# Transposes of a chosen GNN tile in one block ahead of its sums, and weight blocks transposed by fours

**Trace summary.** One profiled execution on the slowest core, in us unless ns is written; L12 is line 12 of the kernel. 1 busy time (PEld: TensorE's weight loads), 2 busy tenths in 40 slices (PEclk: granted clock), 3 DMA queues, 4 the chain that ended last, 5 costly groups with the idle time before them and its releaser, 6 DMA issues.

```text
span 1324.9 us, 20410 instructions
## 1 busy us (share of the span) xinstructions
PE 1239.1 (94%) x6004; PEld 966.9 (73%) x6005; DVE 703.5 (53%) x1921; ACT 438.6 (33%) x785; POOL 232.6 (18%) x286
## 2 busy tenths in 40 slices
PE   4999988989999999999999998799999999999994
PEld 3554455777788887888788877587788888888883
DVE  6778864547453364246333524575554455447552
ACT  3233314245243243224322323322342243225331
POOL 2000010006003102310332023216411111110111
PEclk9999998989999999999999999799999999999998
DMA  9600000163434415442544154118653255337522
GB/s 352 240 1 1 0 33 0 49 208 115 137 123 109 140 53 167 101 126 68 149 103 139 48 175 105 54 25 267 192 172 65 56 143 139 60 58 230 141 48 32
DMA packets 72212, 146.63 MB, mean 111 GB/s; under 512 B 11826, under 2 KB 12560, under 8 KB 72148
## 3 DMA queue, kind: packets, MB, share of 16 engines
q1 hardware_dynamic: 54468, 99.41, 21.6%
q0 software_dynamic: 17680, 46.43, 15.9%
HBM read 87.15 MB, written 58.67 MB: 110 GB/s over the span
## 4 chain that ended last, share of the span: by engine, by line
PE 57%; DMA 7%; DVE 5%; issue 3%; POOL 2%; ACT 1%; DVEq 0%; SPq 0%; POOLq 0%; ACTq 0%
PE B L1992 19%; PE B L1844 16%; PE B L1851 7%; PE B L1775 5%; PE B L1928 3%; DMA arow<-counts,idxA 2%; PE B L1875 2%; DMA xg<-slots 2%; DMA out_rows<-y,y_tok 1%; PE B L1973 1%; POOL slots L716 1%; PE B L2034 1%; PE B L1613 1%; PE B L1868 1%; PE B L1915 0%
## 5 line engine op out<-in xcount | busy, mean ns | idle before, releaser
L1992 PE MATMUL B<-GUWH,xtH 128*128 (+1 forms) x344 | 142.8, 415 | 0.8 <-DVE xtL L1431 0.8
L1992 PE MATMUL B<-GUWH,xtL 128*128 (+1 forms) x344 | 134.6, 391 | 0.0
L1992 PE MATMUL B<-GUWL,xtH 128*128 (+1 forms) x344 | 133.9, 389 | 0.0
L723 POOL DMA_INDIRECT out_rows<-y,y_tok x44 | 68.8, 1564 | 362.5 <-ACT y L967 352.9
L1775 PE MATMUL B<-GH,conv 128*128 128x512 f32 x210 | 82.2, 392 | 3.0 <-ACT conv L850 3.0
L1120 DVE TENSOR_SCALAR key<-iota_key,keyT,neg_win 128x320 bf16<-128x320 int16 x240 | 84.9, 354 | 0.0
L1775 PE MATMUL B<-GL,conv 128*128 128x512 f32 x210 | 81.9, 390 | 0.0
L844 ACT ACTIVATE hsXH<-XT 128x512 fp32r<-128x512 f32 x40 | 25.2, 631 | 161.1 <-PE B L1844 159.2
L1992 PE MATMUL B<-DNWH,htH 128*128 x176 | 75.0, 426 | 1.7 <-DVE htL L1431 1.7
L1992 PEld LDWEIGHTS B<-GUWH,xtL 128*128 128x128 f32 x344 | 64.5, 188 | 14.0
L967 ACT ACTIVATE y<-B,y_gate 128x512 f32<-128x512 f32 x44 | 30.3, 689 | 132.2 <-DVEq L1461 106.0
(11 more groups left out here) (374 smaller groups left out, 2791.9 us busy)
## 6 DMA issues: line engine op xcount, KB each, us to landing
raw<-in_L_ffn_expert_gate_up SPq DMA_DIRECT2D x16, 1024.0 KB, 5.2
slots<-fill SPq DMA_DIRECT2D x5, 2112.0 KB, 19.8
hidden<-tr SPq DMA_DIRECT2D x40, 256.0 KB, 2.0
xg<-slots SPq DMA_DIRECT2D x34, 264.0 KB, 2.7
raw<-in_L_ffn_expert_down SPq DMA_DIRECT2D x8, 1024.0 KB, 5.8
counts<-astage SPq DMA_DIRECT2D x10, 648.0 KB, 3.2
W1R<-in_L_gnn_Wr SPq DMA_DIRECT2D x4, 1024.0 KB, 6.1
W1R<-in_L_gnn_Wl SPq DMA_DIRECT2D x4, 1024.0 KB, 8.3
```

The source lines that it names most:

```text
L723: pool.indirect_dma_start(out=out, out_offset=bass.IndirectOffsetOnAxis(ap=y_tok[:, 0:1], axis=0), in_=y[:, :], in_offset=None, compute_op ...
L1992: last = pe.matmul(bank, rows[a][:, k, :], weights[b](k), start=k == 0 and n == 0, stop=k == KD - 1 and n == 2)
```

**Old kernel.**

| what | before |
|---|---|
| median of 3 runs | 1320.65 us (1320.34 to 1321.92) |
| profiled execution | 1326.99 us, span 1324.9 us |
| PE (TensorE) busy | 1239.1 us, 94% of the span, granted clock 0.983 |
| DVE, ACT, POOL busy | 53%, 33%, 18% |
| PE idle before the transposes of counts, ended by the load of `arow` | 4.4 us in 5 waits |
| PE idle before the sums, ended by ACT's `conv` | 3.0 us in 4 waits |
| PE idle before a product, ended by DVE's `owtL` | 1.8 us in 3 waits |
| start to start of matmuls of one kind in a feed-forward tile | 0.228 us |
| start to start of "three matmuls and a weight block" in such a tile | 1.13 us |

**Computes.**

```python
def sage_conv(h, W_l, b_l, W_r):
    aggr = segment_sum(h[src], dst, num_segments=n) * inv_deg
    return aggr @ W_l + b_l + h @ W_r
for e in range(4):                       # GNN experts
    h = x
    for l in range(2):
        h = relu(sage_conv(h, Wl[e, l], bl[e, l], Wr[e, l]))
    expert_outs.append(h)                # each node keeps its top 2, weighted
...
combined = einsum('td,efd->tef', xf, expert_gate_up)     # feed-forward, 16 experts
hidden = silu(gate) * up
expert_out = einsum('tef,edf->ted', hidden, expert_down) # top 3 per token, gated
```

**Change tried.** In the GNN stage a tile g now begins with the transposes of counts g+1, of `own` g-1 and of `agr` g-1 (18 in one block); then come its 20 sums, then both products of g-1. At the start of the next expert the eight transposes of the last tile stand ahead of the first layer's first tile. ACT and DVE follow that order, and DVE saves the meta columns ahead of its copy of the counts. After the last tile two shared weight blocks are transposed ahead of the last products. In the feed-forward stage the weight blocks are transposed four at a time, behind the gate, the up and the down product. GpSimd's and SyncE's programs are as before.

```diff
@@ -74,7 +74,7 @@
 GCOL, SCOL, TCOL = D, D + 4, D + 8
 WB = GU // P + D // P
 RB = 4
-PREP_BANKS = (3, 4, 6, 7)
+PREP_BANKS = (6, 7, 3, 4)
 PRING = len(PREP_BANKS)
 SHARED_APART = 3
 DUMP = N
@@ -881,31 +881,32 @@
         act.sem_inc(S["ag2_s"], 1)
         act.wait_ge(S["gm_slots"], 1)
-        def own_high(g):
+        def rows_back(g):
+
             act.wait_ge(S["owt_pe"], g + 2)
             act.activation(owt[0][:, :, :], bank4(4), ACT.Relu).then_inc(S["owt_h"], 1)
+            act.wait_ge(S["agt_pe"], g + 1)
+            act.activation(agt[0][:, :, :], bank4(3), ACT.Copy).then_inc(S["agt_h"], 1)
         def chosen_tile(g, first):
+            if not first:
+                rows_back(g - 1)
             act.wait_ge(S["ag2_pe"], g + 1)
             act.wait_ge(S["meta_ok"], g + 1)
             act.activation(agr[:, :], B[2][:, :], ACT.Copy, scale=metas[0][:, 0:1]).then_inc(S["ag2_s"], 1)
             counts_high(g + 1)
-            if not first:
-                own_high(g - 1)
-            act.wait_ge(S["agt_pe"], g + 1)
-            act.activation(agt[0][:, :, :], bank4(3), ACT.Copy).then_inc(S["agt_h"], 1)
         count = tile_counter(act, "act_chosen")
         for e in range(GE):
             for i in range(NT):
                 u = e * NT + i
+                if e > 0 and i == 0:
+                    rows_back(tiles_before(act, count, e) - 1)
                 if u + 2 < GE * NT:
                     rows_high(u + 2)
                 act.wait_ge(S["t_done"], u + 1)
                 act.activation(GH[:, i, :], tr[i % 2][:, :], ACT.Relu).then_inc(S["gh_done"], 1)
-                if e > 0 and i == 0:
-                    own_high(tiles_before(act, count, e) - 1)
                 for k in W2_AFTER.get(i, ()):
                     w2_high(e, k)
                 if i == NT - 3 and e == 0:
@@ -917,7 +918,7 @@
                     w1_high(e + 1, k)
             chosen_tiles(act, count, e, n, chosen_tile, next_weights)
-        own_high(tiles_before(act, count, GE) - 1)
+        rows_back(tiles_before(act, count, GE) - 1)
         for q in range(WB):
             act.wait_ge(S["prep_pe"], q + 1)
@@ -981,17 +982,15 @@
                     act.activation(dest.rearrange("p o k n -> p (o k) n"), bank4(PREP_BANKS[q % PRING]),
                                    ACT.Copy).then_inc(S["prep_h"], 1)
-            blocks(0, 1, 2)
             act.wait_ge(S["gate_pe"], g + 1)
             act.activation(sig[:, :], B[0][:, :], ACT.Sigmoid).then_inc(S["sig_done"], 1)
-            blocks(3, 4, 5, 6, 7)
+            blocks(0, 1, 2, 3, 4, 5, 6, 7)
             xt_high(g + 2)
             rows(g)
-            blocks(8)
+            blocks(8, 9, 10, 11)
             act.wait_ge(S["h_tpe"], g + 1)
             act.activation(ht[0][:, :, :], bank4(2), ACT.Copy).then_inc(S["ht_h"], 1)
-            blocks(9, 10, 11)
             act.reg_add(tile_no, tile_no, 1)
         experts(act, tile)
@@ -1361,11 +1360,13 @@
                     last = rest(conv_low[:, a:a + n, :], bank.rearrange("p (a n) -> p a n", n=P), conv[:, a:a + n, :])
                 last.then_inc(S["cv_l"], 1)
-        def own_low(g):
+        def rows_rest(g):
             dve.wait_ge(S["owt_h"], g + 1)
             dve.scalar_tensor_tensor(owt[1][:, :, :], bank4(4), 0.0, owt[0][:, :, :].bitcast(F32),
                                      op0=ALU.max, op1=ALU.subtract).then_inc(S["owt_l"], 1)
+            dve.wait_ge(S["agt_h"], g + 1)
+            rest(agt[1][:, :, :], bank4(3), agt[0][:, :, :]).then_inc(S["agt_l"], 1)
         def epilogue(g, e, meta_at):
@@ -1381,6 +1382,8 @@
             _, n = tiles_of(dve, e)
             for i in range(NT):
                 u = e * NT + i
+                if e > 0 and i == 0:
+                    rows_rest(tiles_before(dve, count, e) - 1)
                 dve.wait_ge(S["l1_pe"], u + 1)
                 if i == 0:
                     dve.wait_ge(S["b1_in"], 16 * (e + 1))
@@ -1394,7 +1397,6 @@
                 dve.scalar_tensor_tensor(GL[:, i, :], tr[i % 2][:, :], 0.0, GH[:, i, :].bitcast(F32),
                                          op0=ALU.max, op1=ALU.subtract).then_inc(S["gl_done"], 1)
                 if e > 0 and i == 0:
-                    own_low(tiles_before(dve, count, e) - 1)
                     epilogue(tiles_before(dve, count, e) - 1, e - 1, 1)
                 for k in W2_AFTER.get(i, ()):
                     w2_low(e, k)
@@ -1403,7 +1405,8 @@
             def chosen_tile(g, first):
-                counts_rest(g + 1)
+                if not first:
+                    rows_rest(g - 1)
                 dve.tensor_copy(metas[2][:, :], metas[1][:, :]).then_inc(S["g_chain"], 1)
                 dve.wait_ge(S["g_chain"], g * 2 + 1)
                 dve.tensor_copy(metas[1][:, :], metas[0][:, :]).then_inc(S["g_chain"], 1)
@@ -1411,10 +1414,7 @@
                 dve.wait_ge(S["ag2_s"], g + 2)
                 dve.wait_ge(S["ar_in"], g * 16 + 32)
                 dve.tensor_copy(metas[0][:, :], arow[:, INV:AROW]).then_inc(S["meta_ok"], 1)
-                if not first:
-                    own_low(g - 1)
-                dve.wait_ge(S["agt_h"], g + 1)
-                rest(agt[1][:, :, :], bank4(3), agt[0][:, :, :]).then_inc(S["agt_l"], 1)
+                counts_rest(g + 1)
                 if not first:
                     epilogue(g - 1, e, 2)
                     dve.wait_ge(S["ep_done"], g)
@@ -1424,7 +1424,7 @@
                     w1_low(e + 1, k)
             chosen_tiles(dve, count, e, n, chosen_tile, next_weights)
-        own_low(tiles_before(dve, count, GE) - 1)
+        rows_rest(tiles_before(dve, count, GE) - 1)
         epilogue(tiles_before(dve, count, GE) - 1, GE - 1, 1)
         def low_part(dest_l, dest_h, bank, done_sem):
@@ -1485,14 +1485,13 @@
                     low_part(pair[1], pair[0], bank4(PREP_BANKS[q % PRING]), "prep_l")
-            blocks(0, 1, 2)
             dve.wait_ge(S["sig_done"], g + 1)
             dve.tensor_tensor(ug[:, :], sig[:, :], B[0][:, :], ALU.mult).then_inc(S["t_chain"], 1)
-            blocks(3, 4, 5, 6)
+            blocks(0, 1, 2, 3)
             dve.wait_ge(S["t_chain"], g * STEPS + STEPS)
             dve.wait_ge(S["up_pe"], g + 1)
             dve.tensor_tensor(hid[:, :], ug[:, :], B[1][:, :], ALU.mult).then_inc(S["hid_done"], 1)
-            blocks(7)
+            blocks(4, 5, 6, 7)
             dve.wait_ge(S["xt_h"], g + 2)
             low_part(xt[1][:, :, :], xt[0][:, :, :], bank4(2), "xt_l")
@@ -1868,6 +1866,12 @@
                 last = pe.transpose(B[4][:, cols(k)], own[:, cols(k)], ident[:, :])
             last.then_inc(S["owt_pe"], 1)
+        def sum_transposed(g):
+            pe.wait_ge(S["ag2_s"], g + 2)
+            for k in range(KD):
+                last = pe.transpose(B[3][:, cols(k)], agr[:, cols(k)], ident[:, :])
+            last.then_inc(S["agt_pe"], 1)
+
         def counts_back(g):
             pe.wait_ge(S["ar_in"], g * 16 + 16)
             for a in range(NT):
@@ -1879,9 +1883,11 @@
         for e in range(GE):
             _, n = tiles_of(pe, e)
             for i in range(NT):
+                if i == 0 and e > 0:
+                    own_transposed(tiles_before(pe, count, e) - 1)
+                    sum_transposed(tiles_before(pe, count, e) - 1)
                 first_layer(e, i)
                 if i == 0 and e > 0:
-                    own_transposed(tiles_before(pe, count, e) - 1)
                     summed_product(tiles_before(pe, count, e) - 1, e - 1)
                     own_product(tiles_before(pe, count, e) - 1)
                 if i == NT - 3 and e == 0:
@@ -1892,6 +1898,12 @@
                 pe.wait_ge(S["cv_h"], g + 1)
                 pe.wait_ge(S["cv_d"], g + 1)
+                with pe.If(long > 0):
+                    pe.wait_ge(S["cv_l"], g + 1)
+                counts_back(g + 1)
+                if not first:
+                    own_transposed(g - 1)
+                    sum_transposed(g - 1)
                 pe.wait_ge(S["ag2_s"], g + 1)
                 if first:
                     pe.wait_ge(S["t_done"], e * NT + NT - 1)
@@ -1903,25 +1915,17 @@
                 summed(B[2][:, :], conv, GH, GL, between=rows_there, parts=range(NT - 1))
                 with pe.If(long > 0):
                     pe.wait_ge(S["gl_done"], e * NT + NT)
-                    pe.wait_ge(S["cv_l"], g + 1)
                     low_summed(B[2][:, :], conv_low, GH)
                 summed(B[2][:, :], conv, GH, GL, begun=True, between=rows_there, parts=(NT - 1,)).then_inc(S["ag2_pe"], 1)
-                counts_back(g + 1)
                 if not first:
-                    own_transposed(g - 1)
                     summed_product(g - 1, e)
-                pe.wait_ge(S["ag2_s"], g + 2)
-                for k in range(KD):
-                    last = pe.transpose(B[3][:, cols(k)], agr[:, cols(k)], ident[:, :])
-                last.then_inc(S["agt_pe"], 1)
-                if not first:
                     own_product(g - 1)
```

(35 more changed lines are left out.)

**After the run.** Run time went up by 4.1%.

The changed kernel takes 1378.3 us (median of 4, 1375.01 to 1380.55) against 1321.3 us before: 1.041 times the time, 95% interval 1.0391 to 1.0428, so 57 us slower. The forecast was 1361 us with a range of 1346 to 1371. The profiled execution of the changed kernel took 1379.19 us, with a span of 1377.5 us.

A forecast was written before the change was run, and what follows sets the result against it. TensorE was taken to bound gapless runs of chosen tiles in the GNN stage, every 12.0 us. New waits of 19, 18 and 6 us, 43 less 2 given back, made +41 us: 1361 us, range 1346 to 1371.

The forecast's parts named there:

- The direction: Whole kernel: slower, with 95% for slower by over 0.2%, 2% within 0.2% and 3% for faster.
- the main term: GNN stage: counts gathers land 6.9 to 7.0 us behind the sums; new waits of 19 us and 18 us.
- 1.45 us in each of 13 tiles in a run: Runs of chosen tiles: only two products of 2.75 us stand before the counts are needed; new waits of 19 us.
- 7.0 us behind each of the four first tiles: Behind an expert's first tile: no products stand, so 7.0 us wait instead of about 2.0 to 2.5; 18 us.
- 2.5 us of waiting for own rows at three changes of expert: Ahead of the first layer: own rows arrive 8.0 us behind the sums; less 0.6 us waiting gone, 6 us in three.
- the 43 of the sum: GNN stage: the added waits of 19, 18 and 6 us, before 2 us given back.
- TensorE's own time was taken as fixed: GNN stage: the change removes almost no TensorE work; it moves the moment at which the next counts are needed.
- the forecast loss of 41: Whole kernel: 43 us of added waits less 2 us given back, so +41 us.
- 2 us as given back: About 1 us from fewer changes of kind, another 1 us from two weight blocks under the last conversions.
- fewer changes between matmuls and transposes: Feed-forward stage and some in the tiles: 72 changes fewer in that stage, about 0.01 us each; about 1 us gained.
- Two shared weight blocks ahead of the last products: End of the GNN stage: two weight blocks under the last conversions give another 1 us.

**Why the prediction was wrong: the waits were right, the clock was left out.**

**The direction and the main term held.** The kernel took 1378.3 us where it took 1321.3, and 1361 was forecast. The main cause of the 57 us is that the change asks for a gather of edge counts before it can have landed. One buffer of counts exists; the gather for tile g+2 is issued only when the sums of g are scaled and the meta columns (16 columns behind the counts, in the same buffer) are saved. Before, those counts were transposed behind the sums of g+1, and TensorE had two products and the next sums to do until then. The changed order transposes them ahead of those sums, and TensorE waits for them 17 times, 46.4 us in all, where it was 4.4 us. In the trace the link is plain: the sums of a tile are scaled at 564.55 us, the gather runs from 566.78 to 571.4, and the transposes begin at 571.45. Three runs show it as the cause. Moving only the transposes of counts ahead of the sums, in the kernel before, made it 36 us slower. Releasing the gather by an early copy of the meta columns, with TensorE's order kept as changed, took 38 to 43 us back and the period of a run of tiles from 13.7 to 12.0 us. And the feed-forward half of the change alone took 1319.0 us beside 1325.2, so it is no part of the loss.

**The sizes of the waits.** The forecast said 1.45 us in each of 13 tiles in a run; they took 18.4 us in all (46.4 less the four long ones of 7.17, 7.05, 6.82 and 6.92), 1.4 each. It said 7.0 us behind each of the four first tiles, where those four are within 0.2 us; but it took the waits that stood there before as 2.0 to 2.5 us each, and they were 1.7 (6.9 us in four places), so this term is 21 us and not 18. It said 2.5 us of waiting for own rows at three changes of expert: they are 2.3 to 2.5, and with a fourth behind the last tile, which had 1.5 us before, 9.3 us in all. Together the waits in the stage rose by 45.8 us, against the 43 of the sum.

**The step that failed: TensorE's own time was taken as fixed.** The sum held only waits, and counted the same instructions at the same durations. But in the stage of chosen tiles (the second GNN layer and what stands between) they took 434.2 us instead of 420.4, 13.8 us more. With the 2.8 us by which the waits were longer, that is about the 16 us between the forecast loss of 41 and the measured one of 57. In the first of the 7 us waits the granted clock fell (0.54 over the last 4.5 us of it), and the first 4.5 us of work behind it ran at 0.50, the 1.2 GHz level: ten transposes in 2.39 us, where behind a short wait they take 1.31. The waits of 1.2 to 1.7 us in the runs of tiles leave the clock at 1.00. Behind the 2.3 to 2.5 us for own rows the next 24 first-layer matmuls took 5.49 us once and 7.07 and 7.09 us twice. Filling the long waits with matmuls whose result nobody reads brought the kernel to 1370.3 us, with the same late gather and the clock back at 0.983: that is 8 to 13 us by the medians, and 10 us of the 13.8 in the stage itself. The rest goes with the number of waits: the ten transposes behind a wait take 0.22 us more than without one even at full clock, about 3 us over twelve more such places, an estimate. The Trainium skill says in "TensorE: Matmul & The Clock Gate", Part 1, that "the default state is throttled, and activity releases the throttle". By that rule a long new wait costs its length and a stretch at half speed behind it, and the trace agrees, with 0.50 behind the 7 us waits.

**The small terms.** The forecast counted 2 us as given back. One of them was for fewer changes between matmuls and transposes. In the feed-forward stage that gain is hardly to be seen in an expert's first tile (14.43 to 14.39 us), but the waits of the weight blocks for DVE go, and with the blocks by fours alone that stage is 1.9 us shorter. Two shared weight blocks ahead of the last products were to give another 1 us. They gave none. The chain, before and after:

```profile
812.44 0.66 PE B L1868 x4
813.10 5.49 PE B L1851 x24
...
818.79 0.70 DVE yg L1375
...
820.01 4.78 DVE GUWL L1431 x8
```

```profile
865.06 0.67 PE B L1866 x4
...
867.82 5.74 PE B L1849 x24
...
873.76 0.70 DVE yg L1376
...
874.98 4.78 DVE GUWL L1431 x8
```

From the transposes of own rows to DVE's conversion of the shared weights it is 9.9 us now and was 7.6. DVE takes the blocks only after the last epilogue (`yg`), so transposing two of them earlier brings nothing there, and the last products now stand behind them and behind the conversion of both rows.

**What stays open.** Behind an expert's first tile there are no products to cover anything, and two attempts to clear that wait did not end where they were expected. With the gather of counts issued 1 us before the sums' end (1340.5 us) the wait stayed, because it took 7.8 to 8.3 us to land beside the load of the next expert's first-layer weights (W1), in three places; in the fourth, where none is loaded, it took 4.55 us, and the wait was 2.4 us. With the gather issued 5 us earlier still, the wait for counts went, and TensorE waited 17.6 us for own rows and 8.7 us for ACT's copy of the counts instead (1347.2 us). That the load of W1 is what slows the gather there was read from the traces, and no run took it away. The kernel before speaks for it too: there one gather of counts was issued about 3 us behind the load of 3 MB of shared weights, and took 9.1 us. What share of the 57 us the transposes of own rows and of the scaled sums have by themselves was not run either; some 21 us are left beside the 36 of the counts. The traces put most of that down to the counts again: with only their transposes moved, TensorE waited 28.6 us for them, and 46.4 with the other eight transposes, 0.9 us of work, moved from behind the sums to ahead of them.

**What to carry to other kernels.**

Before moving the use of a loaded tile ahead of other work, follow its load back to what releases it, and compare the time from there to landing (here 2.2 + 4.6 us) with the work that is left between. A step that gathers several inputs into one block waits for the last of them, and clearing one wait only uncovers the next. Where a forecast holds new waits of several microseconds on TensorE, add a stretch at half clock behind each: here 7 us of waiting cost about 9, and two of three waits of 2.3 to 2.5 us cost 1.6 us more.

**What the runs showed of the hardware.**

An indirect gather of 128 rows of 5.2 KB landed 4.4 to 4.8 us after its issue in the changed kernel, and 7.8 to 8.3 us when it was issued about 3 us behind a 2 MB load. In the kernel before, one was issued about 3 us behind 3 MB of shared weights, at 782.12, and landed after 9.1 us. The Trainium skill, "DMA: Bandwidth & Descriptors", section "Anatomy of one DMA — SWDGE (gpsimd) path", gives 2.0 us plus the bytes divided by 436e3, in us; by that, 0.66 MB would be 3.5 us, an estimate. The 4.6 us measured here are longer, and the measurement decides.

The granted clock went to half behind a wait of only 2.3 us: over the wait its mean was 1.00, over the 7.5 us of work behind it 0.77. The first matmuls there started 0.43 us apart and the later ones 0.23, and the 24 took 7.07 us where they took 5.49 at another such place.

A kernel became faster by work that nobody needs: 142 matmuls in waits, about 32 us of TensorE time, took 8.5 us off the span.
